# Two attentions of a gated block: score matmuls on 60 rows in alternating halves of the array, and softmax denominators from ScalarE's accumulator

## The chip, the cores and the metric

One core of a Trainium2 chip runs the whole program. The metric is the time of one execution on the device, in microseconds; a kernel's time is the median of its runs. Engines are named as the profile names them: PE is TensorE (PEld its weight loads), DVE is VectorE, ACT is ScalarE, POOL is GpSimd, SP is the engine whose queue issues most transfers.

## What is computed

The reference is a residual block over x, 16 batches of 128 tokens by 256 channels, in four stages. Only the two attentions are touched by the change:

```python
x = x + tanh(g_xattn[0]) * L0_xattn(layernorm(x), ctx, mask, mask, ...)   # first attention
x = x + tanh(g_ffn[0])   * L0_ffn(layernorm(x), ...)                      # experts, top 2 of 16
x = x + tanh(g_xattn[1]) * L1_xattn(layernorm(x), ctx, mask2, ...)        # second attention
x = x + tanh(g_ffn[1])   * L1_ffn(layernorm(x), ...)                      # experts, top 4 of 16

# first attention: the 128 "tokens" are the channels, 16 heads of 8; the 256 positions are attended
dot  = q^T k / sqrt(8) per head                 # 256 x 256
dot  = mask * dot - (1 - mask) * 1e6
out  = (softmax(dot) * mask) @ v
# second attention: 128 positions, 16 heads of 16, projections quantised to 8 bits
attn = softmax(q k^T / 4 + mask2);  o = attn @ v;  out = dyn_quant(o) @ quant(wo)
```

## The kernel before, in words

The four stages run one after the other. Each is a block in which every engine has its own program, written out by hand, and semaphores order them. The batch loop is unrolled four times (`U = 4`), and buffers indexed by `b.u` or `b.u % 2` rotate with it.

**First attention** (`attention0`). q and k are wanted exactly, but the scores run in bf16, so each of q and k is split into three bf16 parts (`split_qk` on POOL, L386 to L392). Six products of parts, 8 channels of a head each, make 48 rows; three rows for the row maximum and nine for the mask follow: 60 rows. SP moves them (`move_stacks`): it writes the parts to DRAM (L331), waits for them, loads the mask rows (L321) and then the product rows back in the stacked order (L346 into `qstk`, L347 into `kstk`). The even head of a pair lies on partitions 0 to 59, the odd head on 64 to 123. `qstk` holds both heads of a pair side by side; `kstk` has one column block for each head, in which the other head's partitions are zero, so that a matmul over all 128 rows picks one head. ACT fills the stacks with zeros at the start (L445, `fill_stacks`), and SP waits for that with the semaphore `zeroed`.

Two passes of scores are made. In the a-pass (`a_chunk`, L654) a chunk is one matmul of 512 columns: both heads of a pair for one half of the queries; 16 chunks make a batch, and DVE takes the maximum of each (`maxima`, L552), from two PSUM banks `psA` in turn. POOL splits the maxima into bf16 parts (`split_max`, L411 to L417), PE transposes them (`transpose_max`, L661), and ACT sends them through DRAM into the three maximum rows of `qstk`. In the b-pass (`b_chunk`, L672) a chunk is one head, two matmuls of 256 columns into one of two banks `psB`, and ACT takes the exponential of each chunk (L496). PE then weighs the values (`weigh`, L685, four column strips of 32 side by side; the denominators come from columns of ones), turns the result (L698), DVE normalises (L560 to L567), PE turns it back (L705), and DVE adds it to x (L573).

PE's program sets the order. In `quad` it issues b-chunk c of batch b and then a-chunk c of batch b+2, and puts other work between chunks: `weigh` in every second one, `project_qk` of batch b+4 (L633, L635) after chunk 9, `project_v` after chunk 13, `transpose_max` of batch b+1 after chunk 2 and `turn_raw` after chunk 6. A b-chunk waits for the exponential two chunks back and an a-chunk for the maximum two chunks back. The a-pass of a batch begins when its eight loads have landed (`stack_loaded`). DVE's program takes maxima of chunks 8 and 9, then `bias_qk` of batch b+4 (L534), then the next maxima, and normalises after chunk 7 of the following batch.

**Second attention** (`attention1`). PE makes the scores (L1217), DVE scales and masks them (L1081) and takes the maxima of all heads (L1088), ACT makes 16 exponentials of 128x128 a batch (L957), PE transposes them (L1227), ACT copies them out (L965), and `weigh_values` (L1241) multiplies each head's 128x128 by its values (`vpad`) and, in a second set of matmuls, by a block of ones (`onespad`), so that the denominators stand in the same layout as the numerators. DVE inverts the denominators, 128x256 (L1092), and multiplies (L1096); PE transposes the result to `psO` (L1250); DVE quantises it in a chain of six operations (`quantise`, L1101 to L1113); PE transposes (L1256), ACT copies (L970), PE projects (L1262), DVE scales (L1119), POOL adds the bias and x (L908, L911). The engines' programs are staggered: while batch b is quantised, scores are made for b+3, exponentials for b+2, and values weighed for b+1.

Of the kernel before, what the change touches and what calls it, by code (L numbers as in the profile page):

```python
# [15 lines left out]
P = 128  # L16
# [187 lines left out]
def attention0(nc, a, keep):  # L204
# [6 lines left out]
    with ExitStack() as ctx:  # L211
# [22 lines left out]
        kstk = m.sb("kstk", [P, U, H0, D], BF16)  # L234
# [26 lines left out]
        mcol_T, mcol_ready, zeros_made, zeroed, padded = m.sems("mcol_T mcol_ready zeros_made zeroed padded")  # L261
# [29 lines left out]

        @block.sync
        def _(sp):
# [144 lines left out]
        def _(act):  # L438
            act.wait_ge(mcol_T, 1)
            nc.scalar.activation(mcol[:].rearrange("p s b -> p (s b)"), psV[:, 0:2 * NB], ACT.Copy).then_inc(mcol_ready, 1)  # L440
            def fill_stacks(u):

                for stk in (kstk, qstk):
                    flat = stk[:, u].rearrange("p h t -> p (h t)").bitcast(F32).rearrange("p (n t) -> p n t", t=2 * D)
                    last = nc.scalar.activation(flat, zeros[:].unsqueeze(1).broadcast_to(list(flat.shape)), ACT.Copy)  # L445
                last.then_inc(zeroed, 1)

            act.wait_ge(zeros_made, 1)
            for u in range(U // 2):
                fill_stacks(u)  # L450

# [6 lines left out]
            for u in range(U // 2, U):  # L458
                fill_stacks(u)
# [51 lines left out]
        def _(dve):  # L511
# [107 lines left out]
        def _(pe):  # L619
# [25 lines left out]

            def a_chunk(b, c):
# [18 lines left out]
            def b_chunk(b, c):  # L665
# [1407 lines left out]
```

## Time and profile before

| | us |
|---|---|
| median of 3 runs | 1137.92 |
| lowest, highest | 1137.3, 1144.43 |
| the profiled execution, its own time | 1142.25 |
| its span, first to last instruction | 1140.3 |
| first attention, loop over batches, first to last exponential (L496) | 65.8 to 304.8 of the span |
| second attention, exponentials (L957) | 566.9 to 749.0 of the span |

The span is read from the profile of one execution; 1.95 us of that execution's time lie around it. Times in the rows are microseconds from the span's start.

### The profile page before, as it was taken

To read this page: it belongs to the slowest core of one execution; us is meant where nothing else is said; L and a number is where in the kernel's file an instruction comes from. 1 tells how busy PE (TensorE), PEld (TensorE's weight loads), DVE (VectorE), ACT (ScalarE), POOL (GpSimd) and SP (SyncE) were. 2 spreads that over 40 slices of the span, in tenths; PEclk is the share of its full clock that TensorE was granted. 3 is DMA by queue.
4 is the path that set the end of the run, shared out by engine and by line. 5 is a ranking of instruction groups with operands and counts; after the bars stand their busy time and mean duration, and the time that the engine had idled before them with its cause. 6 is when DMAs were issued, how large, how long until landed. Compare 5 with 4: busy or idle time off the path is not lost. (4 is left out here: it accounts for less than half of the span.)

```text
span 1140.3 us, 22153 instructions
## 1 busy us (share of the span) xinstructions
PE 834.9 (73%) x6402; PEld 579.6 (51%) x6403; DVE 797.2 (70%) x1995; ACT 545.4 (48%) x1224; POOL 510.1 (45%) x593
## 2 busy tenths in 40 slices
PE   2699999999772866701578999865329999999940
PEld 1234444443271654401246665545318999999930
DVE  7887788887258211237878898846796878888848
ACT  6045566666622533314256666641125656565522
POOL 5624244440013777732314344312145666667634
PEclk9589999999955999955899999975559999999985
DMA  6945646652061333341000000001922222222339
GB/s 233 184 108 109 134 111 132 134 119 53 3 217 36 99 101 101 105 158 42 7 15 22 14 14 14 0 2 61 420 120 70 91 88 90 90 83 97 83 103 302
DMA packets 107014, 113.04 MB, mean 99 GB/s; under 512 B 10704, under 2 KB 97632, under 8 KB 106208
## 3 DMA queue, kind: packets, MB, share of 16 engines
q1 hardware_dynamic: 91056, 76.46, 24.3%
q0 software_dynamic: 12288, 33.57, 9.6%
q10 hardware_dynamic: 3616, 2.36, 1.0%
q8 instruction: 25, 0.41, 0.2%
q14 instruction: 29, 0.24, 0.1%
HBM read 76.12 MB, written 36.24 MB: 99 GB/s over the span
## 5 line engine op out<-in xcount | busy, mean ns | idle before, releaser
L552 DVE TENSOR_REDUCE a_nm<-a_psA 128x2 f32<-128x512 f32 x256 | 168.0, 686 | 45.6 <-PE a_psA L654 43.1
L496 ACT ACTIVATE a_E<-a_psB 128x512 f32<-128x512 f32 x256 | 145.1, 597 | 95.7 <-PE a_psB L672 72.8
L1855 PEld LDWEIGHTS L_t_psG<-L_t_xT,L_t_wtile 128*128 128x128 f32 x1280 | 153.5, 193 | 14.1 <-issue 12.0
L1855 PE MATMUL L_t_psG<-L_t_xT,L_t_wtile 128*128 128x128 f32 x1280 | 159.1, 278 | 2.0 <-ACT L_t_xT L1683 1.9
L1653 POOL DMA_INDIRECT L_results<-L_t_y,L_target x128 | 127.4, 995 | 73.3 <-DVE L_t_y L1810 54.0
L1647 POOL DMA_INDIRECT L_t_x<-L_normed,L_source x128 | 124.6, 974 | 56.1 <-PE L_t_psX L1843 24.8
L654 PE MATMUL a_psA<-a_kstk,a_qstk 128*128 128x512 bf16 x256 | 105.6, 415 | 14.3 <-DMA a_kstk<-a_stack 10.8
L892 POOL TENSOR_TENSOR a_kexp<-a_kT,a_headmask 128x1024 f32<-128x1024 f32 x32 | 60.0, 1897 | 114.8 <-DVE a_kT L1064 114.8
L672 PE MATMUL a_psB<-a_qstk,a_kstk 128*128 128x256 bf16 x512 | 99.6, 279 | 4.5 <-ACT a_E L496 3.7
L1710 ACT ACTIVATE L_t_wtile<-L_wup 128x1024 f32 x80 | 83.6, 1046 | 23.1 <-issue 14.2
L1878 PE MATMUL L_t_psY<-L_wdown,L_t_h 128*128 x320 | 82.6, 381 | 1.6 <-DVE L_t_y L1810 1.1
L685 PE MATMUL a_psND<-a_E,a_vpad 128*32 128x256 f32 x1024 | 82.6, 395 | 0.1
L1783 DVE TENSOR_TENSOR L_t_biased<-L_t_psG,L_up_bias 128x512 f32<-128x512 f32 x80 | 55.3, 691 | 33.8 <-PE L_t_psG L1855 31.7
L957 ACT ACTIVATE a_E<-a_S,a_nmax 128x128 f32<-128x128 f32 x256 | 77.8, 390 | 0.0
L1775 DVE TENSOR_TENSOR L_t_glu<-L_t_psG,L_t_sig 128x96 f32<-128x96 f32 x48 | 12.4, 257 | 88.4 <-ACT L_t_sig L1695 88.4
L672 PEld LDWEIGHTS a_psB<-a_qstk,a_kstk 128*128 128x128 bf16 x512 | 36.6, 98 | 73.5 <-ACT a_E L496 41.7
L1217 PE MATMUL a_psS<-a_kexp,a_qT 128*128 128x512 f32 x128 | 65.3, 635 | 7.6 <-DVE a_S L1081 7.5
L1683 ACT ACTIVATE L_t_xT<-L_t_psX 128x256 f32<-128x256 f32 x128 | 48.6, 379 | 38.9 <-PE L_t_psX L1843 38.8
L1843 PE MATMUL L_t_psX<-ident,L_t_x 128*128 128x128 f32 x256 | 51.2, 283 | 17.4 <-DMA L_t_x<-L_normed,L_source 17.1
L1949 DVE SCALAR_TENSOR_TENSOR x<-L_c_rows,L_share,x 128x256 f32<-128x256 f32 x72 | 40.3, 632 | 31.8 <-DMA L_c_rows<-L_results 31.7
L1695 ACT ACTIVATE L_t_sig<-L_t_gate 128x256 f32<-128x256 f32 x80 | 33.4, 417 | 60.5 <-DVE L_t_gate L1787 60.5
L1878 PEld LDWEIGHTS L_t_psY<-L_wdown,L_t_h 128*128 128x128 f32 x320 | 54.5, 190 | 6.7 <-issue 2.6
(247 smaller groups left out, 1711.5 us busy)
## 6 DMA issues: line engine op xcount, KB each, us to landing
L_c_rows<-L_results SPq DMA_DIRECT2D x24, 512.0 KB, 4.7
a_stack<-a_hi SPq DMA_DIRECT2D x32, 192.0 KB, 2.5
a_qstk<-a_stack SPq DMA_DIRECT2D x32, 192.0 KB
a_kstk<-a_stack SPq DMA_DIRECT2D x32, 192.0 KB
a_stack<-a_mid SPq DMA_DIRECT2D x32, 128.0 KB, 2.2
L_normed<-L_r_xn SPq DMA_DIRECT2D x2, 2048.0 KB, 8.3
L_wdown<-in_L_down SPq DMA_DIRECT2D x1, 4096.0 KB, 35.0
L_wup<-in_L_up SPq DMA_DIRECT2D x1, 3072.0 KB, 15.8
```

The costliest lines, as they stand in the source:

```text
L496: nc.scalar.activation(E[:, c % 8], psB[c % 2][:], ACT.Exp, scale=SCALE0).then_inc(b_exp, 1)
L552: nc.vector.tensor_reduce(nm[:, v, c // 8, h:h + 2], psA[c % 2][:], AX.X, ALU.max, negate=True)\
L654: nc.tensor.matmul(psA[c % 2][:], qstk[:, b.u, p, tt * P:tt * P + P], kstk[:, b.u, 2 * p:2 * p + 2, :], start=True, stop=True).then_inc(a_ ...
L672: last = nc.tensor.matmul(psB[c % 2][:, st, :], kstk[:, b.u, h, st * P:st * P + P], qstk[:, b.u, h // 2, :], start=True, stop=True)
L685: last = nc.tensor.matmul(psND[v][32 * i:32 * i + 32, q // 2, :], vpad[:, b.u, st, head(4 * q + i), :], E[:, (4 * q + i) % 8, st, :], star ...
L957: last = nc.scalar.activation(E[:, v, h, :], S[:, v, h, :], ACT.Exp, bias=nmax[:, v, h:h + 1])
L1217: nc.tensor.matmul(psS[c % 2][:], qT[:, v, c // 2, :], kexp[:, v, 4 * c:4 * c + 4, :], start=True, stop=True).then_inc(scored, 1)
L1647: nc.gpsimd.indirect_dma_start(x[:, n % XB, :], None, cfg.normed, bass.IndirectOffsetOnAxis(ap=cfg.source[:, n:n + 1], axis=0))\
L1653: nc.gpsimd.indirect_dma_start(cfg.results, bass.IndirectOffsetOnAxis(ap=cfg.target[:, n:n + 1], axis=0), y[:, n % XB, :], None).then_inc( ...
L1710: nc.scalar.activation(wtile[:, b.u % 2], cfg.wup[:, bass.ds(e, 1)].rearrange("p o k f -> p (o k) f"), ACT.Copy)\
L1855: last = nc.tensor.matmul(psG[b.u][:, f * P:f * P + P], wtile[:, b.u % 2, k, f * P:f * P + P], xT[:, b.u % 2, k, :], start=(k == 0), stop= ...
L1878: last = nc.tensor.matmul(psY[v][:], hidden, cfg.wdown[:, bass.ds(e, 1), k, :], start=(k == 0), stop=(k == HT - 1))
```

## The change

In the first attention `kstk` gets one block for each pair of heads, as `qstk` has, and no zeros: each score matmul takes its 60 rows, on partitions 0 to 59 for an even head and 64 to 123 for an odd one (`rows_of`). An a-chunk is now two matmuls of 256 columns for two heads of the same half; its order (`chunk`) is such that it lies on the half opposite to the b-chunk that goes with it. PE issues the four matmuls of a pair of chunks alternately: b, a, b, a; both chunks' waits stand ahead of the first. The zero fills and their semaphore go. The maxima are written with a step of two.

In the second attention each exponential also writes the sum of its row to `den` (ScalarE's accumulator output). The matmuls with ones go. `normalise` becomes `collect`: it inverts 128x16 denominators once the exponentials are done, and copies the numerators out. The multiplication by the inverse moves behind the transpose, to the head of `quantise`, which now has seven operations, of which the maximum and the first rounding read SBUF instead of PSUM. The exponentials of batch b+2 wait, in addition, for the inverse of batch b.

```diff
-        kstk = m.sb("kstk", [P, U, H0, D], BF16)
+        kstk = m.sb("kstk", [P, U, H0 // 2, D], BF16)
+        def rows_of(e):
+            return slice(HALF * e, HALF * e + ROWS + MAXROWS + MASKROWS)
+        def chunk(c):
+            q, k = c // 4, c % 4
+            return q // 2, 1 - q % 2, k
...
-                    for w, dst in ((0, qstk[r1:r2, b.u]), (1, kstk[r1:r2, b.u, e::2, :])):
+                    for w, dst in ((0, qstk[r1:r2, b.u]), (1, kstk[r1:r2, b.u])):
...
-                    sp.wait_ge(zeroed, b.u + 1)
                     load_maskrows(b)
...
-                    sp.dma_start(kstk[r0:r1, b.u, e::2, :], rows[1, e]).then_inc(stack_loaded[b.u], 16)
+                    sp.dma_start(kstk[r0:r1, b.u], rows[1, e]).then_inc(stack_loaded[b.u], 16)
...
-            act.wait_ge(zeros_made, 1)
-            for u in range(U // 2):
-                fill_stacks(u)
...
-                    h = 2 * (c % 8)
-                    nc.vector.tensor_reduce(nm[:, v, c // 8, h:h + 2], psA[c % 2][:], AX.X, ALU.max, negate=True)\
-                        .then_inc(a_max, 1)
+                    tt, e, k = chunk(c)
+                    nc.vector.tensor_reduce(nm[:, v, tt, 4 * k + e:4 * k + e + 3:2], psA[c % 2][:], AX.X, ALU.max,
+                                            negate=True).then_inc(a_max, 1)
...
+            def a_half(b, c, x):
+                tt, e, k = chunk(c)
+                r, p = rows_of(e), 2 * k + x
+                done = nc.tensor.matmul(psA[c % 2][:, x, :], qstk[r, b.u, p, tt * P:tt * P + P], kstk[r, b.u, p, :],
+                                        start=True, stop=True)
+                if x:
+                    done.then_inc(a_scores, 1)
...
-                tt, p = c // 8, c % 8
-                nc.tensor.matmul(psA[c % 2][:], qstk[:, b.u, p, tt * P:tt * P + P], kstk[:, b.u, 2 * p:2 * p + 2, :],
-                                 start=True, stop=True).then_inc(a_scores, 1)
+                for x in range(2):
+                    a_half(b, c, x)
...
-            def b_chunk(b, c):
+            def b_and_a(b, c, n2):
                 if c == 0:
                     pe.wait_ge(max_loaded[b.u], b.t * 32 + 32)
                 pe.wait_ge(b_exp, b.after(16, c - 1 + EXP_FREE))
+                if n2:
+                    if c == 0:
+                        pe.wait_ge(stack_loaded[n2.u], n2.t * 128 + 128)
+                    pe.wait_ge(a_max, n2.after(16, c - 1))
                 h = head(c)
+                r = rows_of(h % 2)
                 for st in range(2):
-                    last = nc.tensor.matmul(psB[c % 2][:, st, :], kstk[:, b.u, h, st * P:st * P + P],
-                                            qstk[:, b.u, h // 2, :], start=True, stop=True)
-                last.then_inc(b_scores, 1)
+                    done = nc.tensor.matmul(psB[c % 2][:, st, :], kstk[r, b.u, h // 2, st * P:st * P + P],
+                                            qstk[r, b.u, h // 2, :], start=True, stop=True)
+                    if st:
+                        done.then_inc(b_scores, 1)
+                    if n2:
+                        a_half(n2, c, st)
```

And in the second attention:

```diff
-            nc.gpsimd.memset(onespad[:].rearrange("p e d -> p (e d)"), 0.0).then_inc(padded, 1)
...
                         act.wait_ge(e_T, b.after(4, -4))
+                        act.wait_ge(den_inv, b.after(1, -1))
                 for h in range(4 * c, 4 * c + 4):
-                    last = nc.scalar.activation(E[:, v, h, :], S[:, v, h, :], ACT.Exp, bias=nmax[:, v, h:h + 1])
+                    last = nc.scalar.activation(E[:, v, h, :], S[:, v, h, :], ACT.Exp, bias=nmax[:, v, h:h + 1],
+                                                accum_out=den[:, v, h:h + 1])
...
-            def normalise(b):
+            def collect(b):
+                v = b.u % 2
+                dve.wait_ge(exp_done, b.after(1, 1))
+                nc.vector.reciprocal(rden[:, v, :], den[:, v, :]).then_inc(den_inv, 1)
                 dve.wait_ge(av_done, b.after(2, AV_FREE + 2))
-                nc.vector.reciprocal(rden[:], psND[:, 1]).then_inc(den_inv, 1)
-                dve.wait_ge(den_inv, b.after(1, 1))
                 if not known_first(b, 1):
                     dve.wait_ge(o_T, b.after(1, 0))
-                nc.vector.tensor_tensor(oT[:], psND[:, 0], rden[:], ALU.mult).then_inc(o_ready, 1)
+                nc.vector.tensor_copy(oT[:], psN).then_inc(o_ready, 1)
...
                 dve.wait_ge(o_T, b.after(1, 1))
-                nc.vector.tensor_reduce(omax[:, v:v + 1], psO, AX.X, ALU.max, apply_absolute_value=True).then_inc(o_step, 1)
+                dve.wait_ge(den_inv, b.after(1, 1))
+                nc.vector.tensor_tensor(o[:, v, :].rearrange("p (h d) -> p h d", d=HD1),
+                                        psO.rearrange("p (h d) -> p h d", d=HD1),
+                                        rden[:, v, :].unsqueeze(2).broadcast_to([P, H1, HD1]), ALU.mult).then_inc(o_step, 1)
+                dve.wait_ge(o_step, b.after(6, 1))
+                nc.vector.tensor_reduce(omax[:, v:v + 1], o[:, v, :], AX.X, ALU.max, apply_absolute_value=True)\
+                    .then_inc(o_step, 1)
...
                 for e in range(2):
-                    for w in range(2):
-                        for i in range(4):
-                            h = 8 * o + 2 * i + e
-                            lhsT = onespad[:, e, :] if w else vpad[:, b.u, h, :]
-                            last = nc.tensor.matmul(psND[32 * i:32 * i + 32, w, o, :], lhsT, ET[:, h, :],
-                                                    start=(o == 0 and e == 0 and w == 0), stop=(o == 1 and e == 1),
-                                                    skip_group_check=True)
+                    for i in range(4):
+                        h = 8 * o + 2 * i + e
+                        last = nc.tensor.matmul(psN[32 * i:32 * i + 32, o, :], vpad[:, b.u, h, :], ET[:, h, :],
+                                                start=(o == 0 and e == 0), stop=(e == 1), skip_group_check=True)
```

## Rows read from the trace of the kernel before

**Rows 1.** The page, busy time of each engine over the span

```profile
PE 834.9 (73%) x6402; PEld 579.6 (51%) x6403; DVE 797.2 (70%) x1995; ACT 545.4 (48%) x1224; POOL 510.1 (45%) x593
```

**Rows 2.** Stretches: length, busy (instructions) PE, PEld, DVE, ACT, POOL; clock, DMA

```profile
162.00:270.00 108.00, 103.19 (x892) 49.62 (x892) 87.57 (x159) 68.19 (x128) 41.96 (x70) 1.00 0.60 126
640.00:680.00 40.00, 36.34 (x355) 24.50 (x355) 35.43 (x67) 25.77 (x76) 15.63 (x12) 1.00 0.05 15
```

**Rows 3.** Timeline of PE: start, length, line, tiles, how many, [idle before <-releaser]

```profile
199.34 0.64 PE L685 MATMUL a_psND<-a_E,a_vpad 128*32 128x256 f32 x8
199.91 0.39 PE L672 MATMUL a_psB<-a_qstk,a_kstk 128*128 128x256 bf16 x2
200.14 0.38 PE L654 MATMUL a_psA<-a_kstk,a_qstk 128*128 128x512 bf16 x1
200.36 0.38 PE L672 MATMUL a_psB<-a_qstk,a_kstk 128*128 128x256 bf16 x2
```

**Rows 4.** Timelines of PE, DVE and SP: from one wait for a stack to the next

```profile
192.90 0.39 PE L654 MATMUL a_psA<-a_kstk,a_qstk 128*128 128x512 bf16 x1 [0.52 <-DMA a_kstk<-a_stack]
...
202.54 0.47 DVE L534 SCALAR_TENSOR_TENSOR a_qk<-a_psQK,a_bq,a_mask_all 128x256 f32<-128x256 f32 x1
...
208.84 0.41 SPq L331 DMA_DIRECT2D a_stack<-a_hi  x1
...
217.53 0.33 SPq L347 DMA_DIRECT2D a_kstk<-a_stack  x1
...
223.48 0.39 PE L654 MATMUL a_psA<-a_kstk,a_qstk 128*128 128x512 bf16 x1 [0.25 <-DMA a_kstk<-a_stack]
```

**Rows 5.** Timeline of DVE: three maxima in a row

```profile
204.25 1.87 DVE L552 TENSOR_REDUCE a_nm<-a_psA 128x2 f32<-128x512 f32 x3
```

**Rows 6.** Timeline of PE: projection, transpose of the maxima's parts, next projection

```profile
200.79 0.59 PE L633 MATMUL a_psQK<-a_xn,a_wq 128*128 x2
...
209.99 0.27 PE L661 MATMUL a_psV<-ident_bf,a_nmparts 128*128 128x128 bf16 x2
...
215.96 0.59 PE L633 MATMUL a_psQK<-a_xn,a_wq 128*128 x2
```

**Rows 7.** Timelines of ACT and SP at the start: last zero fill, first load of mask rows

```profile
25.76 1.04 ACT L445 ACTIVATE a_qstk<-a_zeros 128x1024 f32<-128x1024 f32 x1
...
31.56 0.41 SPq L321 DMA_DIRECT2D a_qstk<-a_maskrows  x1
```

**Rows 8.** Timelines of DVE, ACT and PE in one step of the second attention

```profile
650.58 1.76 DVE L1092 RECIPROCAL a_rden<-a_psND 128x256 f32<-128x256 f32 x1 [1.03 <-PE a_psND L1241]
...
657.21 0.38 ACT L970 ACTIVATE a_qoT<-a_psX 128x256 bf16<-128x256 bf16 x1 [2.90 <-PE a_psX L1256]
...
659.29 0.60 ACT L965 ACTIVATE a_ET<-a_psE 128x512 f32<-128x512 f32 x1 [0.34 <-PE a_psE L1227]
660.81 0.60 ACT L965 ACTIVATE a_ET<-a_psE 128x512 f32<-128x512 f32 x1 [0.92 <-PE a_psE L1227]
...
661.71 0.40 PE L1241 MATMUL a_psND<-a_ET,a_onespad 128*32 128x128 f32 x8
661.92 0.40 PE L1241 MATMUL a_psND<-a_ET,a_vpad 128*32 128x128 f32 x8
...
662.61 1.76 DVE L1092 RECIPROCAL a_rden<-a_psND 128x256 f32<-128x256 f32 x1 [1.09 <-PE a_psND L1241]
...
664.88 0.44 PE L1250 MATMUL a_psX<-ident,a_oT 128*128 128x128 f32 x2 [0.35 <-DVE a_oT L1096]
```

**Rows 9.** Groups of instructions on ACT: busy us, mean ns of one | idle before

```profile
L957 ACT ACTIVATE a_E<-a_S,a_nmax 128x128 f32<-128x128 f32 x256 | 77.8, 390 | 0.0
...
L440 ACT ACTIVATE a_mcol<-a_psV 128x32 f32<-128x32 f32 x1 | 0.2, 197 | 1.0 <-PE a_psV L623 1.0
```

**Rows 10.** Stretches: after a stall of 2.65 us, and a stage with PE 75% busy

```profile
130.00:134.00 4.00, 3.53 (x24) 1.48 (x28) 1.98 (x3) 1.57 (x3) 0.00 (x0) 0.70 0.61 184
380.00:420.00 40.00, 29.82 (x159) 22.51 (x157) 9.00 (x35) 16.59 (x68) 30.48 (x32) 1.00 0.33 102
```

More of the change, by code:

```diff
@@ L440, in _ @@
             nc.scalar.activation(mcol[:].rearrange("p s b -> p (s b)"), psV[:, 0:2 * NB], ACT.Copy).then_inc(mcol_ready, 1)
[L441 to L446, printed above, removed]
-            act.wait_ge(zeros_made, 1)
-            for u in range(U // 2):
-                fill_stacks(u)
             act.wait_ge(mask_step, 5)
@@ L457, in _ @@
             last.then_inc(maskrows_made, 1)
-            for u in range(U // 2, U):
-                fill_stacks(u)
             act.sem_inc(b_exp, EXP_FREE)
@@ L710, in quad @@
                 for i in range(4):
-                    b_chunk(b, 4 * q + i)
-                    if not b.ahead(2).known_past(NB):
-                        a_chunk(b.ahead(2), 4 * q + i)
+                    b_and_a(b, 4 * q + i, None if b.ahead(2).known_past(NB) else b.ahead(2))
                     between(i)
@@ L808, in attention1 @@
         ET = m.sb("ET", [P, H1, P])
-        rden, oT = m.sb("rden", [P, KT, P]), m.sb("oT", [P, KT, P])
+        rden, oT = m.sb("rden", [P, 2, H1]), m.sb("oT", [P, KT, P])
+        o = m.sb("o", [P, 2, D])
         omax, so, rso = (m.sb(n, [P, 2]) for n in ("omax", "so", "rso"))
@@ L872, in _ @@
             nc.gpsimd.memset(headmask[:], 1.0).then_inc(padded, 1)
-            nc.gpsimd.memset(onespad[:].rearrange("p e d -> p (e d)"), 0.0).then_inc(padded, 1)
             nc.gpsimd.memset(vpad[:].rearrange("p u h d -> p (u h d)"), 0.0).then_inc(padded, 1)
-            pool.wait_ge(padded, 3)
-            for e in range(2):
-                nc.gpsimd.memset(onespad[:, e, HD1 * e:HD1 * e + HD1], 1.0)
+            pool.wait_ge(padded, 2)
             nc.gpsimd.affine_select(out=headmask[:], in_=headmask[:], compare_op=ALU.is_ge, fill=0.0, base=0,
                                     pattern=[[-HD1, 8]], channel_multiplier=1).then_inc(padded, 1)
-            pool.wait_ge(padded, 4)
+            pool.wait_ge(padded, 3)
             nc.gpsimd.affine_select(out=headmask[:], in_=headmask[:], compare_op=ALU.is_ge, fill=0.0, base=HD1 - 1,
@@ L1047, in _ @@
             dve.wait_ge(swb_gated, 1)
-            dve.wait_ge(padded, 4)
+            dve.wait_ge(padded, 3)
             def scale_q(b):
@@ L1100, in quantise @@
                 dve.wait_ge(o_T, b.after(1, 1))
-                nc.vector.tensor_reduce(omax[:, v:v + 1], psO, AX.X, ALU.max, apply_absolute_value=True).then_inc(o_step, 1)
-                dve.wait_ge(o_step, b.after(5, 1))
+                dve.wait_ge(den_inv, b.after(1, 1))
[5 more added lines that the diff above has]
+                    .then_inc(o_step, 1)
+                dve.wait_ge(o_step, b.after(6, 2))
                 nc.vector.tensor_scalar(so[:, v:v + 1], omax[:, v:v + 1], 1.0 / 127.0, QEPS, ALU.mult, ALU.max)\
                     .then_inc(o_step, 1)
-                dve.wait_ge(o_step, b.after(5, 2))
+                dve.wait_ge(o_step, b.after(6, 3))
                 nc.vector.reciprocal(rso[:, v:v + 1], so[:, v:v + 1]).then_inc(o_step, 1)
-                dve.wait_ge(o_step, b.after(5, 3))
-                nc.vector.tensor_scalar(oround[:], psO, rso[:, v:v + 1], ROUND, ALU.mult, ALU.add).then_inc(o_step, 1)
-                dve.wait_ge(o_step, b.after(5, 4))
+                dve.wait_ge(o_step, b.after(6, 4))
+                nc.vector.tensor_scalar(oround[:], o[:, v, :], rso[:, v:v + 1], ROUND, ALU.mult, ALU.add).then_inc(o_step, 1)
+                dve.wait_ge(o_step, b.after(6, 5))
                 nc.vector.tensor_scalar(oround[:], oround[:], ROUND, 127.0, ALU.subtract, ALU.min).then_inc(o_step, 1)
-                dve.wait_ge(o_step, b.after(5, 5))
+                dve.wait_ge(o_step, b.after(6, 6))
                 dve.wait_ge(qo_T, b.after(1, QO_FREE - 1))
@@ L1137, in _ @@
                     score(scored_b, range(4))
-            normalise(b0)
+            collect(b0)
             def step(b):
@@ L1151, in step @@
                 if not n1.known_past(NB):
-                    normalise(n1)
+                    collect(n1)
             all_batches(dve, step)
@@ L1175, in _ @@
             pe.wait_ge(qx_ready, 1)
-            pe.wait_ge(padded, 4)
+            pe.wait_ge(padded, 3)
             def transpose_inputs(b):
```

6 lines of the change are left out of this document (3 added, 3 removed).

## The prediction

> **What bounds the kernel now.** The page comes first: no engine is busy for three quarters of the span [rows 1], so each stage has to be read by itself. The busy times by stretch come second [rows 2]. In the first attention (162 to 270) PE is busy 103.19 of 108 us, 96%, at the full clock, DVE 81%, ACT 63%, and the DMA engines 60%. In the second (640 to 680) PE has 91%, DVE 89%, ACT 64%. By that view both are PE's. The timelines come third, and they say something more: at the beginning of an a-pass PE waits for its stack to land, 0.52 us at 192.90 and 0.25 us at 223.48 [rows 4]. So a chain of transfers is already nearly as late as PE. The two waits are 30.58 us and two batches apart, 15.29 us a batch. In a batch PE is then busy for 14.6 us, DVE for 12.4 and ACT for 9.7.
>
> **First attention, what the pairing can save.** A b-chunk of two matmuls starts 0.23 us ahead of the a-chunk behind it, and that 0.22 us ahead of the next [rows 3]. If a and b run side by side on the two halves, a pair takes 0.23 instead of 0.45: 16 times 0.22 is 3.5 us a batch, and PE falls from 14.6 to 11.1 us. No row shows two row halves at once. The nearest row is the weighing, in which matmuls on four column strips stand: eight of them take 0.57 us from start to the next chunk [rows 3], where eight one after another at 0.115 (half of a b-chunk) would take 0.92. So strips do run beside each other, and I take the full 0.22; the bounds are 0.22 and 0.
>
> The DVE would then be the busiest, at 12.4 us, and a batch could save 2.9 us. I don't count that, because of the chain [rows 4]. It runs: wait for a stack ends at 192.90; ten chunks later the projection for four batches on is made, and its bias starts on DVE at 202.54 (9.64 us); POOL splits q and k; SP writes the parts from 208.84 on, waits for them, loads mask rows and stacks, the last issued at 217.53 and done by 217.86; they land at 223.48. From the bias to the landing are 20.94 us. The change leaves them as they are: the same bytes in the same 512-byte runs, the same POOL operations, the same issues. Only the 9.64 us get shorter. In them DVE takes ten maxima at 0.62 (three in 1.87 [rows 5]), 6.2 us, and normalises. That takes 1.1 us at most: 12.4 less 16 maxima (9.9) less two biases of 0.47 leaves 1.6 for the normalising and two additions. With 0.4 for the first chunk's matmuls that is 7.7 us. PE's ten pairs, ACT's exponentials and DVE hand over through two banks each, and I add 0.6 for it: 8.3 us. A batch becomes (20.94 + 8.3) / 2 = 14.6 us and saves 0.67. Twelve batches carry a projection: 8 us. Of the last four, two still have an a-pass and no loads to make; there I count 1.5 us each, about half of PE's 3.5. The last two have no a-pass and keep their time. Sum: 11 us less. The bounds are 31 less (the chain gives way) and 10 more (in the rivals).
>
> A second loop is close behind: from projection to the transpose of the maxima's parts 9.20 us (bias, split of q and k, split of the maxima on POOL), and from there to the next projection 5.97 [rows 6], 15.2 in all. The second part holds seven chunks and shortens in the same proportion (8.3/9.64) to 5.1: 14.3 us, just not last.
>
> **The other edits there.** The zero fills end on ACT at 26.80, and SP comes to its first mask rows at 31.56 [rows 7]: they are hidden with 4.8 us to spare, and leaving them and their semaphore out gives nothing. The 32 a-chunks before the loop go through DVE, which takes the same maxima; each has one weight load more. Bounds: nothing, or half a b-chunk each, 3.7 us; I take nothing, since the second matmul of a b-chunk hides its own load today. In the loop the b-chunk now also stands behind the waits for the maximum and, at chunk 0, for the stack. Behind it on PE wait all later chunks, and ACT for the exponentials; ACT has 5 us a batch to spare, so I count 0.
>
> A rule of the Trainium skill speaks against the change. The rows show that a group of eight weighings takes 0.57 us where its columns would take 0.22, two rounds of four strips at the b-chunk's pace [rows 3]; 0.35 us go in and out of the strips, 0.17 a change. The page TensorEngine Tiling (Array Packing), section Key Properties, says that a change of tiling mode, not of the tile alone, drains the engine; by it the projections and transposes, which keep 128 rows, now pay it too. The second rival gives its time.
>
> **Second attention.** A step takes 12.03 us, from one inversion to the next (650.58 and 662.61 [rows 8]).
> - PE: four groups with ones go, each 0.21 (661.71 to 661.92): 0.86 with the last one's end. PE waits 0.35 for the product at 664.88, behind an inversion of 1.76 us that no longer stands there. 12.03 - 0.86 - 0.35 = 10.8 us.
> - DVE: idle 1.09, so busy 10.9. The inversion goes (1.76 and a gap of 0.03) and one of a sixteenth of the elements comes: between 0.11 (in proportion) and 0.4, I take 0.25. A multiplication of 128x256 from PSUM is added, 0.47 as the bias of that shape [rows 4]; copy for multiplication is even, and two reads from SBUF instead of PSUM I count at nothing. 9.9 us: not last.
> - ACT: idle 2.90 + 0.34 + 0.92, so busy 7.87. The 2.90 are spare. The 0.34 stay, and of the 0.92 half a group of weighings (0.43) goes: 8.70 us plus 16 times the accumulator's price x. No row shows x. The exponentials take 390 ns each and follow each other at 304 (77.8 us for 256), so 86 ns overlap [rows 9]. Below, x is 0. Above, it is a separate instruction as long as the shortest on ACT, 197 ns [rows 9], that overlaps with neither neighbour: 0.28. If it overlaps as the others do it is 0.11, if only the one overlap is gained that it also costs, 0.20. I take 0.15: 8.70 + 2.4 = 11.1 us.
>
> ACT then ends last, 0.3 ahead of PE, and a step saves 0.93; over twelve full steps 11 us. The last three steps lose the inversion from their path, some 1.5 us in all after the longer exponentials at the end; the exponentials of the first two batches cost about as much more ahead of the loop. The new wait holds up all 16 exponentials of b+2, and behind them ACT's copies, for which PE waits. It ends with an inversion that DVE makes in its own gap before the weighing ends, 1.2 us long after the change; I count 0, at most 0.5 a step. The memset that goes on POOL lies far ahead of its use. Sum: 11 us less; bounds 17 less (x up to 0.12, PE last) and 19 more (x of 0.28).
>
> **The sum.** 22 us less. The profiled execution, 1142.25 of which 1140.3 are the span, would be 1120; it lies 4.3 above the median of the runs, so the forecast is 1137.9 - 22 = 1116.
>
> **The rivals.**
> 1. *The pairing passes through to DVE.* For it: PE is 96% busy. Against: the waits for the stack. If the loads land earlier, a batch takes 12.4 + 0.6 = 13.0, 2.3 less; twelve of them and 3 give 31, with the second attention 42: 1096.
> 2. *Changes of tile.* Eight changes a batch are new (two each around the transposes of maxima, of the raw result and back, one at each of two projections), 1.4 us of PE at 0.17. Five of them lie in the 9.64 us: 0.9 us more, (20.94 + 9.2) / 2 = 15.1, a saving of 0.2 a batch. First attention 5 less, in all 16: 1122.
> 3. *The halves run one after another*, so that the change doesn't do what it says, and changes of tile come on top. PE then has 14.6 + 1.4 = 16.0 us a batch, 0.7 more; over 14 batches 10 more, with the second attention 1 less: 1137.
> 4. *The accumulator makes ACT the bound* (the slower side). With x = 0.28 a step takes 8.70 + 4.5 = 13.2, 1.2 more over twelve steps; with the ends some 5 more, 19 in all, against 11 less in the first: 1146. It decides from x = 0.21, where a step is back at 12.03.
> 5. *The clock.* After a stall of 2.65 us the four us from 130 on had a granted clock of 0.70, a mixture of the levels 1.2 and 2.4 GHz, and lost about 1.2 us by it [rows 10]. If the wait for the stack does that in every batch, the loss comes into the 9.64 us, the first attention gains nothing, and 1127 is left. Against it: the stretch from 380 on, in which PE also stands still for a quarter of the time, kept 1.00, all of it at 2.4 GHz [rows 10].
>
> **How the numbers follow.** Forecast 0.47, rivals 0.10, 0.15, 0.08, 0.15 and 0.05. A measurement of this kernel can tell about 1%, 11.4 us: faster means below 1126.5. Of the forecast 0.43 lies there, all of the first rival and 0.11 of the second: 0.64. Slower are 0.03 of the third, 0.07 of the fourth and 0.02 of the fifth: 0.12. The rest, 0.24, is within 1%. The forecast's own range is 1106 to 1127. The range to hold 8 times in 10 goes from just under the first rival, 1094, to the fourth, 1146.
>
> **What would show it.** Right: PE's busy time in the first attention falls to about 11 us of a batch of 14.6, a- and b-matmuls start a few tens of ns apart, and the wait ahead of an a-pass names the stack's transfer and grows to 2 us or more; in the second, ACT's wait ahead of its copy for the projection (2.90) is nearly gone and a step takes 10.8 to 11.1. Wrong: batches of 13 us without that wait (rival 1); PE still 95% busy (2, 3); exponentials with their sums 0.5 us apart or more (4); a clock under 0.9 in the loop (5).

## The result, and the profile after

The changed kernel takes 1130.1 us, median of six runs (1128.2 to 1131.9), against 1141.2 of the kernel before (six runs): a ratio of 0.9895, 95% interval 0.9878 to 0.9912. That is 11 us less by the medians and 12 by the ratio, where 22 were forecast. The forecast of 1116 was subtracted from 1137.9, the median shown then; 3.3 of the distance is that median. The profiled execution took 1128.2, of which 1126.5 are the span. It is the fastest of its six, and the profiled one of the kernel before (1142.25) lies 1 above its median, so the two traces differ by 3 us more than the medians do.

The page's busy times after, to set beside [rows 1], and the two stretches of [rows 2]:

```profile
PE 801.7 (71%) x6146; PEld 541.8 (48%) x6147; DVE 779.0 (69%) x2011; ACT 559.5 (50%) x1472; POOL 509.1 (45%) x590
```

```profile
162.00:270.00 108.00, 92.37 (x1032) 36.35 (x1032) 89.06 (x161) 70.57 (x132) 41.11 (x66) 0.98 0.57 118
640.00:680.00 40.00, 34.29 (x297) 22.35 (x294) 33.57 (x69) 32.09 (x128) 20.24 (x16) 1.00 0.06 16
```

In the first attention PE's share fell from 96 to 86%, and DVE (82%), ACT (65%) and the transfers moved by little: PE's time became idle time. In the second ACT rose from 64 to 80%. The stages' ends say where the time went. The last addition to x of the first attention ends at 304.7 instead of 310.2, 5.5 less. From the first exponential of the second attention (562.2, before 566.9) to the end of its last projection on PE (762.4, before 776.5) it is 9.4 less. The rest is 1 longer.

The timeline of the changed kernel's first attention, PE, ACT, DVE and SP, answers [rows 3, 4]:

```profile
188.48 0.28 PE L680 MATMUL a_psB<-a_qstk,a_kstk 60*128 60x256 bf16 x1 [1.23 <-DMA a_kstk<-a_stack]
...
192.38 0.28 PE L680 MATMUL a_psB<-a_qstk,a_kstk 60*128 60x256 bf16 x1 [0.81 <-DVE a_nm L547]
...
193.60 0.66 PE L709 MATMUL a_psND<-ident,a_raw 128*128 128x128 f32 x4
194.19 0.28 PE L680 MATMUL a_psB<-a_qstk,a_kstk 60*128 60x256 bf16 x1
194.19 0.28 PE L645 MATMUL a_psA<-a_kstk,a_qstk 60*128 60x256 bf16 x1
194.31 0.27 PE L680 MATMUL a_psB<-a_qstk,a_kstk 60*128 60x256 bf16 x1
...
190.63 0.36 ACT L460 ACTIVATE a_nmT<-a_psV 48x256 bf16<-48x256 bf16 x1
191.17 0.37 ACTq L462 DMA_DIRECT2D a_maxrows<-a_nmT  x1
191.66 1.09 ACT L491 ACTIVATE a_E<-a_psB 128x512 f32<-128x512 f32 x2 [0.66 <-PE a_psB L680]
...
188.94 2.52 DVE L547 TENSOR_REDUCE a_nm<-a_psA 128x2 f32<-128x512 f32 x4 [1.12 <-PE a_psA L645]
191.64 0.69 DVE L547 TENSOR_REDUCE a_nm<-a_psA 128x2 f32<-128x512 f32 x1 [0.18 <-PE a_psA L645]
192.84 0.69 DVE L547 TENSOR_REDUCE a_nm<-a_psA 128x2 f32<-128x512 f32 x1 [0.51 <-PE a_psA L645]
193.74 0.69 DVE L547 TENSOR_REDUCE a_nm<-a_psA 128x2 f32<-128x512 f32 x1 [0.20 <-PE a_psA L645]
194.65 0.69 DVE L547 TENSOR_REDUCE a_nm<-a_psA 128x2 f32<-128x512 f32 x1 [0.22 <-PE a_psA L645]
195.25 0.35 DVE L555 RECIPROCAL a_rden<-a_psND 128x32 f32<-128x32 f32 x1
...
196.54 1.29 DVE L547 TENSOR_REDUCE a_nm<-a_psA 128x2 f32<-128x512 f32 x2 [0.15 <-issue]
197.75 0.47 DVE L529 SCALAR_TENSOR_TENSOR a_qk<-a_psQK,a_bq,a_mask_all 128x256 f32<-128x256 f32 x1
...
204.04 0.41 SPq L340 DMA_DIRECT2D a_stack<-a_hi  x1
...
209.34 0.35 SPq L330 DMA_DIRECT2D a_qstk<-a_maskrows  x1
...
211.14 0.32 SPq L354 DMA_DIRECT2D a_qstk<-a_stack  x1
...
218.87 0.28 PE L680 MATMUL a_psB<-a_qstk,a_kstk 60*128 60x256 bf16 x1 [1.34 <-DMA a_kstk<-a_stack]
...
219.10 0.27 PE L680 MATMUL a_psB<-a_qstk,a_kstk 60*128 60x256 bf16 x1
```

A b- and an a-matmul begin together (194.19), the next two 0.12 later, and a pair of chunks takes 0.23 (218.87 to 219.10): the halves do run side by side. But the wait ahead of a batch's first pair (1.23 at 188.48, 1.34 at 218.87) still names the stack. The two are 30.39 us and two batches apart, before 30.58 [rows 4]. From the wait's end to the bias (188.48 to 197.75) are 9.27, before 9.64; from the bias to the landing 21.12, before 20.94. In the chain SP issues its writes from 204.04 on, stands still until 209.34, then issues four loads of mask rows, and only at 211.14 the first load of a stack. Over the whole loop PE's waits for a stack add up to 11.3 us; in the kernel before they were 8.3, with 2.55 at 97.0 and 2.65 at 130.5, far longer than the two of [rows 4].

One row has to be read with care: the 0.81 at 192.38 is put down to a maximum. Chunk 5 waits for the maximum of chunk 3, over since 191.46 (four from 188.94), and for the exponential of chunk 3. That one starts at 191.66, behind a copy (190.63) and a transfer's issue (191.17), and ends 0.1 ahead of the pair. What the pair's common waits change is that a late maximum now also holds up the b-chunk of its pair; behind a late exponential the a-chunk stood before too, as it came after the b-chunk in PE's order.

The second attention of the changed kernel, groups on ACT over ten steps, then the timeline of one step, to set beside [rows 8, 9]:

```profile
L965 ACT ACTIVATE a_E<-a_S,a_nmax 128x128 f32<-128x128 f32 x160 | 61.7, 388 | 1.9 <-DVE a_rden L1102 1.9
L965 ACT ACTIVATION_READ_ACCUMULATOR a_E<-a_S,a_nmax 128x1 f32 x160 | 30.1, 188 | 0.0
...
L979 ACT ACTIVATE a_qoT<-a_psX 128x256 bf16<-128x256 bf16 x10 | 3.8, 384 | 10.0 <-PE a_psX L1269 10.0
```

```profile
644.70 0.24 DVE L1102 RECIPROCAL a_rden<-a_den 128x16 f32<-128x16 f32 x1
...
644.97 0.40 ACT L965 ACTIVATE a_E<-a_S,a_nmax 128x128 f32<-128x128 f32 x1 [0.54 <-DVE a_rden L1102]
...
645.28 0.19 ACT L965 ACTIVATION_READ_ACCUMULATOR a_E<-a_S,a_nmax 128x1 f32 x1
645.37 0.39 ACT L965 ACTIVATE a_E<-a_S,a_nmax 128x128 f32<-128x128 f32 x1
...
645.76 0.39 ACT L965 ACTIVATE a_E<-a_S,a_nmax 128x128 f32<-128x128 f32 x1
...
648.07 0.36 ACT L949 ACTIVATE a_qxT<-a_psTQ 128x256 bf16<-128x256 bf16 x1
...
648.48 0.39 PE L1204 MATMUL a_psTQ<-a_qwT,a_qxT 128*128 128x256 bf16 x2 [1.14 <-ACT a_qxT L949]
...
652.19 0.28 PE L1269 MATMUL a_psX<-ident_bf,a_qo 128*128 128x128 bf16 x2
...
652.50 0.39 ACT L979 ACTIVATE a_qoT<-a_psX 128x256 bf16<-128x256 bf16 x1 [0.99 <-PE a_psX L1269]
...
655.71 0.24 DVE L1102 RECIPROCAL a_rden<-a_den 128x16 f32<-128x16 f32 x1
...
656.24 0.39 ACT L965 ACTIVATE a_E<-a_S,a_nmax 128x128 f32<-128x128 f32 x1
```

The accumulator is read by an instruction of its own, 188 ns long. It lies beside its neighbours, but these no longer overlap each other: exponentials follow each other at 0.385 (645.37, 645.76), before at 0.304 [rows 9]. So the price x is 0.08, not 0.15. In return PE waits for ACT's copy of the projection's input (648.07, then PE at 648.48), ACT waits 0.99 a step for the quantised result (652.50), and in every second step ACT waits 0.27 or 0.54 for the inversion (0.54 at 644.97). A step takes 11.53 (mean of ten), before 12.09, forecast 11.1.

### The profile page after: what moved, and what is told of

It is laid out like the page before. It is cut to its first block and busy times, and to the rows that moved or that the text cites. A ratio compares the mean times of both kernels' runs of the same rounds, so it can differ in the third digit from the quotient of the medians.

```text
span 1126.5 us, 22030 instructions
## 1 busy us (share of the span) xinstructions
PE 801.7 (71%) x6146; PEld 541.8 (48%) x6147; DVE 779.0 (69%) x2011; ACT 559.5 (50%) x1472; POOL 509.1 (45%) x590
## 5 line engine op out<-in xcount | busy, mean ns | idle before, releaser
L680 PE MATMUL a_psB<-a_qstk,a_kstk 60*128 60x256 bf16 x512 | 97.2, 282 | 29.9 <-DMA a_kstk<-a_stack 11.3
L645 PE MATMUL a_psA<-a_kstk,a_qstk 60*128 60x256 bf16 x512 | 105.3, 300 | 5.9 <-DVE a_nm L547 3.3
L965 ACT ACTIVATE a_E<-a_S,a_nmax 128x128 f32<-128x128 f32 x256 | 98.8, 389 | 2.4 <-DVE a_rden L1102 2.4
L680 PEld LDWEIGHTS a_psB<-a_qstk,a_kstk 60*128 60x128 bf16 x512 | 31.3, 95 | 109.8 <-issue 40.1
L1233 PE MATMUL a_psS<-a_kexp,a_qT 128*128 128x512 f32 x128 | 67.9, 656 | 7.2 <-DVE a_S L1090 7.0
```

The source lines that it names most:

```text
L645: done = nc.tensor.matmul(psA[c % 2][:, x, :], qstk[r, b.u, p, tt * P:tt * P + P], kstk[r, b.u, p, :], start=True, stop=True)
L680: done = nc.tensor.matmul(psB[c % 2][:, st, :], kstk[r, b.u, h // 2, st * P:st * P + P], qstk[r, b.u, h // 2, :], start=True, stop=True)
L965: last = nc.scalar.activation(E[:, v, h, :], S[:, v, h, :], ACT.Exp, bias=nmax[:, v, h:h + 1], accum_out=den[:, v, h:h + 1])
L1233: nc.tensor.matmul(psS[c % 2][:], qT[:, v, c // 2, :], kexp[:, v, 4 * c:4 * c + 4, :], start=True, stop=True).then_inc(scored, 1)
```

## The experiments

Differences between kernels below are differences of their ratios to the kernel before, times 1141 us. "Batch" is the mean of twelve, from the first b-matmul of the second batch to that of the fourteenth; "x" is the end of the last addition to x in the first attention; "step" the mean of ten in the second.

| kernel | median | ratio, 95% | batch | x | step |
|---|---|---|---|---|---|
| before | 1141.2 | | 15.66 | 310.2 | 12.09 |
| changed | 1130.1 | 0.9895 (0.9878 to 0.9912) | 15.25 | 304.7 | 11.53 |
| e1_first_only | 1140.9 | 0.9994 (0.9983 to 1.0006) | 15.37 | 306.2 | 12.09 |
| e2_second_only | 1130.9 | 0.9905 (0.9880 to 0.9930) | 15.76 | 310.6 | 11.55 |
| e3_rows_early | 1120.1 | 0.9810 (0.9784 to 0.9835) | 14.66 | 297.8 | 11.55 |
| e4_before_rows_early | 1132.4 | 0.9922 (0.9896 to 0.9947) | 14.86 | 298.7 | 12.09 |
| e6_proj_earlier | 1117.3 | 0.9790 (0.9774 to 0.9806) | 14.37 | 294.6 | 11.54 |
| e7_den4 | 1126.9 | 0.9871 (0.9853 to 0.9889) | 15.53 | 308.1 | 11.35 |
| e8_qx_early | 1122.3 | 0.9837 (0.9819 to 0.9855) | 15.33 | 305.8 | 10.84 |
| e9_all | 1107.5 | 0.9694 (0.9671 to 0.9718) | 14.39 | 295.2 | 10.74 |
| e10_no_sums | 1122.3 | 0.9825 (0.9797 to 0.9853) | 15.46 | 306.6 | 11.15 |
| e11_adjacent | 1119.6 | 0.9778 (0.9747 to 0.9809) | 14.58 | 307.5 | 10.73 |
| e12_readmax_sp | 1105.3 | 0.9667 (0.9643 to 0.9691) | 14.38 | 293.7 | 10.74 |
| e13_no_pairing | 1111.2 | 0.9742 (0.9717 to 0.9766) | 14.84 | 298.5 | 10.73 |
| e14_half_max | 1100.3 | 0.9640 (0.9612 to 0.9668) | 14.20 | 286.5 | 10.74 |

**The two halves alone.** Each run takes one attention function from the changed kernel and the other from the kernel before.

> The first attention as changed, the second as before. The prediction gave it 11 us less than before, the rival of the tile changes 5 less. If the two halves of the change add up, the two traces give 5.5 less (the last addition to x of the first attention lies at 304.7 instead of 310.2). If the first attention's change costs or gives something in the stages behind it, it is another number than 5.5 by over 1.5 us.

> The second attention as changed, the first as before. The prediction gave it 11 us less than before. By the two traces it is 9 less, if the halves add up. The theory that the accumulator is the price that was mis-sized (0.15 forecast) expects exponentials 0.45 us apart or more; the rival theory (the step is a loop through ACT and PE, with the accumulator cheap) expects them under 0.40 apart and PE waiting about 1 us a step for ACT's copy for the projection.

The second attention alone gives 10.8 us of the 12 that both give; the first alone 0.7 (1.9 less to 0.7 more). In the first run's trace its own stage is 4.0 shorter, and the stages behind it are longer by as much. The experts' stages, whose code is the same in every run of the table, differ by up to 1.9 and 2.7 us between traces: 256.6 to 258.4 us from x to the first exponential of the second attention, and 360.2 to 362.9 behind the second attention. So where those 3 us are is not settled. Five traces have the first attention as changed (the changed kernel, e1_first_only, e7_den4, e8_qx_early, e10_no_sums) and end it at 304.7 to 308.1; two have it as before and end it at 310.2 and 310.6. In the traces the pairing thus gives 2 to 6 us, 4 by the means, and 5.5 is near the upper end. In e2_second_only the exponentials are 0.385 apart: the accumulator is cheap.

**The chain out of the way, with and without the pairing.**

```diff
+                else:
+                    sp.wait_ge(b_scores, b.after(H0, H0 * (1 - U)))
+                load_maskrows(b)
                 sp.wait_ge(stack_written, b.after(96, 96))
                 sp.sem_inc(parts_moved, 1)
-                if not first_turn(b):
-                    sp.wait_ge(b_scores, b.after(H0, H0 * (1 - U)))
-                    load_maskrows(b)
```

> The changed kernel, but SP loads a batch's mask rows while the parts' writes are under way, instead of behind their landing; the same loads, in another order. Theory A (the chain of transfers sets the first attention): the chain loses the 1.8 us of the four issues in every two batches, a batch falls from 15.25 us until something else is last, by the batches that had no wait for the stack at 14.4 to 14.5; thirteen batches by 0.8 are 9 to 10 us less than the changed kernel. Theory B (changes of tile size and the hand-over between TensorE and DVE set it): a batch stays at 15.0 or more, and it is under 3 us less.

> The same edit on the kernel before. There TensorE is busy 14.6 of a batch of 15.3 to 15.7, so by theory A only its waits for the stack can go: 8.3 us in the whole stage at most, and a batch stays at 15.2 or more. If instead the chain alone set the time in both kernels, both edits would give the same gain.

On the changed kernel it gives 9.7 us, as theory A expected, on the kernel before 8.9. The two are equal within their intervals. The second is about the 8.3 of that kernel's waits for the stack, of which its trace keeps 0.1; but its batch falls to 14.86, below the 15.2 of the expectation. Of the 11.3 of the changed kernel 4.3 are left. So the chain came last in both kernels. The stretch 100 to 200 of both runs, columns as in [rows 2], e4_before_rows_early first:

```profile
100.00:200.00 100.00, 97.04 (x840) 48.93 (x853) 84.81 (x156) 64.07 (x119) 44.42 (x65) 1.00 0.62 129
```

```profile
100.00:200.00 100.00, 87.96 (x980) 35.55 (x980) 86.54 (x158) 66.17 (x122) 45.16 (x68) 1.00 0.64 132
```

Without the pairing PE is now the bound, 97%; with it PE has 88%, DVE 87%, and a batch is just 0.2 shorter. Between these two runs x differs by 0.9, and the time by 12.8, of which the second attention alone is 10.8: the pairing is worth 1 to 2 us here.

**Is it the opposite halves that save?** The run with the mask rows early, and in `chunk`:

```diff
-            return q // 2, 1 - q % 2, k
+            return q // 2, q % 2, k
```

> The changed kernel with the mask rows loaded early, so that the chain is out of the way; besides, the a-matmuls use the same half of the array as the b-matmuls beside which they are issued, not the opposite one. If the opposite halves are what lets a and b run side by side, TensorE needs 0.22 us more for each of 16 pairs, its 12.8 us of a batch become 16.3, and a batch rises from 14.5 to 16 or more: some 20 to 25 us above the run with the mask rows early alone. If the pairing is worth nothing because other things set the batch, it stays within 3 us of that run.

At the full clock a batch takes 16.05 (batches 6 to 12), 1.4 above the run with opposite halves: as expected, the halves are what saves, 0.2 us a pair and more than the batch can use. It is also what the third rival counted for halves that run one after another, 16.0. The run's time says something else: 1142.6 to 1189.0 in four executions. In the trace, of the one that took 1189.0, TensorE stayed at the granted clock of 0.50, 1.2 GHz, far into the loop, 28.1 us a batch:

```profile
80.00:150.00 70.00, 70.00 (x366) 31.21 (x362) 33.39 (x57) 25.52 (x45) 18.98 (x28) 0.50 0.35 76
150.00:190.00 40.00, 40.00 (x205) 17.98 (x205) 19.99 (x34) 14.95 (x28) 7.33 (x12) 0.50 0.36 64
190.00:210.00 20.00, 19.70 (x173) 9.73 (x171) 14.88 (x28) 11.27 (x21) 7.69 (x11) 0.94 0.49 98
210.00:300.00 90.00, 88.26 (x817) 45.81 (x810) 71.54 (x127) 55.05 (x103) 38.53 (x60) 1.00 0.56 121
```

PE was busy 70.00 of 70 us at 0.50; the clock rose after 190 without a rest before it. The changed kernel has a little of this at the loop's start: in the four us from 68 on it is granted 0.50, before 1.00, and its first batch takes 14.8 instead of 14.1; in other traces of the same two codes it takes 14.6 to 15.5 and 14.6.

**What is last behind the chain.** Projection and bias one chunk earlier, with the mask rows early; then e9_all, the four edits together (the two of the second attention stand below); and on e9_all three lone groups of transposes moved to a weighing, the maxima's loads moved from ACT's program to SP's, the pairing undone, and half the maxima. The edits of e6_proj_earlier, e11_adjacent (likewise for the other two groups), e12_readmax_sp and e14_half_max:

```diff
-                    if project and i == 1:
+                    if project and i == 0:
                         project_qk(n4)
...
-                    maxima(n2, (8, 9))
+                    maxima(n2, (8,))
                 if not n4.known_past(NB):
                     bias_qk(n4)
...
-                    if i == 2 and last is not None:
+                    if i == 3 and last is not None:
                         turn_raw(last)
...
             def step(b):
+                if not b.ahead(1).known_past(NB):
+                    read_max(b.ahead(1))
                 if not b.ahead(4).known_past(NB):
                     move_stacks(b.ahead(4))
...
-  psA[c % 2][:], AX.X, ALU.max,
+  psA[c % 2][:, :, 0:P], AX.X, ALU.max,
```

> The changed kernel with the mask rows loaded early, and the projection of q and k and its bias one chunk earlier. Theory A' (with the stack's chain relieved, the second loop sets a batch: projection, split on POOL, transpose of the maxima's parts, then seven chunks to the next projection): the second loop loses one chunk, 0.6 to 0.7 us, a batch falls from 14.5 to 13.9 or so, twelve of them give 6 to 8 us. Theory B' (TensorE and DVE handing the maxima over set 14.5): the POOL waits of 0.2 to 0.4 go, a batch stays within 0.2, and the gain is under 3 us.

> The changed kernel with the four earlier edits together: mask rows early, projection one chunk earlier, four buffers for the denominators, ScalarE's copy for the projection behind four exponentials. If the edits act on different waits they add up: 12.8 less in the first attention and 7.9 plus 3.3 in the second, 24 less than the changed kernel, about 1106. If the two edits of the second attention shorten the same loop, the step ends at TensorE's or DVE's own work, 10.5 to 10.8, and it is 1108 to 1112.

> The run with the four edits, and TensorE's three lone groups of transposes in each batch of the first attention (of the maxima's parts, of the raw result, and back) moved by one chunk to stand right ahead of a weighing, so that three fewer pairs of chunks are left and entered again. If the changes of tile size set a batch, three of them at 0.1 to 0.2 us go: 0.3 to 0.6 a batch, 5 to 8 us less than the run with the four edits. If the hand-overs between TensorE, DVE and ScalarE set it, it is within 2 us, or slower where a transposed result is now late.

> The run with the four edits, and the two loads of the maxima's rows of each batch issued by SP instead of ScalarE, whose exponentials stood still for 1.37 us behind their issue. Since each pair of chunks waits for the exponential and for the maximum of two chunks before, the theory of the hand-overs expects 0.3 to 0.5 us a batch from it, 4 to 7 us less than the run with the four edits. If DVE's own work and the second loop set the batch, it is within 2 us.

> The four edits without the pairing: the first attention as before (full stacks, a- and b-matmuls one after another), with the mask rows early and the projection one chunk earlier, and the second attention of the run with the four edits. TensorE then has its 14.6 to 14.95 us a batch as in the run of the kernel before with the mask rows early, against 14.5 in the run with the four edits. If the pairing is worth only what is between these, it is 3 to 6 us slower than the run with the four edits, 1111 to 1114; if the pairing is worth TensorE's whole 3.5 us a batch as soon as the chain is out of the way, it would be 20 us or more slower; if the longer stretch at 1.2 GHz at the loop's start eats the rest, it is even.

> The run with the four edits, but DVE takes each maximum over the first half of the keys only, so that its 16 reductions a batch have half the elements (this leaves out half of the maximum; the quotient does not depend on which number is subtracted). If what sets 14.5 us a batch is DVE with its hand-over (12.6 us busy of 14.5), a batch falls by 1 us or more, to 13.5 or less, and the time by 12 us or more; if it is TensorE and ScalarE, with the changes of tile size, or the second loop through POOL, a batch stays at 14.2 to 14.5, and the time within 4 us.

The earlier projection gives 2.3 us and 0.3 a batch: theory B' by the time, though the waits for POOL are gone. e9_all is 22.9 us below the changed kernel, close to the sum, and with e12_readmax_sp the fastest that leaves nothing out. Fewer changes of tile size do not help: the batch is 0.2 longer, not 0.3 to 0.6 shorter. In the trace most of what this run is slower (9.6 us by the ratios) came at the loop's end, where the granted clock fell; the trace is of an execution of 1120.7, and two of the six took 1112.5 and 1113.6. Stretches of e11_adjacent, then e9_all:

```profile
270.00:278.00 8.00, 7.17 (x72) 2.67 (x68) 1.32 (x4) 6.02 (x12) 0.99 (x4) 1.00 0.02 5
278.00:286.00 8.00, 6.88 (x42) 2.18 (x40) 0.42 (x1) 4.14 (x8) 0.00 (x0) 0.61 0.01 3
286.00:294.00 8.00, 8.00 (x49) 2.74 (x49) 0.84 (x3) 4.54 (x9) 0.00 (x0) 0.50 0.01 2
```

```profile
278.00:286.00 8.00, 7.80 (x80) 2.73 (x76) 0.98 (x3) 7.05 (x14) 0.00 (x0) 1.00 0.01 2
```

SP's issues change nothing in a batch; the 3 us by the ratios are within their intervals, against the 4 to 7 expected of the hand-overs. Halving DVE's reductions takes 0.2 off a batch, where over 1 was expected if DVE set it: PE's waits for the maxima fall from 8.3 to 2.3 us between 80 and 290, but waits of up to 1.74 for the stack come back, 5.4 in all. (Its other 4 us come ahead of the loop, whose first b-matmul is at 61.6 instead of 65.9.) So at 14.4 the chain, DVE and the hand-overs lie within 0.2 us of each other; which one is last in which batch these runs leave open. Undoing the pairing costs 5.5 us there by the ratios (0.9742 against 0.9694, whose intervals just overlap), 3.6 by the medians and 3.3 by x. That is in the range expected: 3 to 6 us are its worth with both edits of the chain made.

**Second attention.** Four buffers for the denominators (ACT then waits for an inversion two batches older); the copy for the projection after four exponentials; and no accumulators:

```diff
-        den = m.sb("den", [P, 2, H1])
+        den = m.sb("den", [P, U, H1])
...
-                    if c == 1 and more[4]:
+                    if c == 0 and more[4]:
                         evacuate_inputs(b.ahead(4))
...
-  bias=nmax[:, v, h:h + 1], accum_out=den[:, v, h:h + 1])
+  bias=nmax[:, v, h:h + 1])
```

> The changed kernel with four buffers for the denominators instead of two, so that ScalarE's exponentials no longer stand behind the inversion of the batch before. In the changed kernel every second step ScalarE waits 0.54 us there, and steps alternate between 11.0 and 11.8. If that wait is on the path, the long steps fall to 11.3 and it is 3 us less than the changed kernel (0.25 a step); if not, within 1 us, and the step finds another wait.

> The changed kernel, but ScalarE copies the transposed input for the projection behind four exponentials instead of behind eight. Theory L (the step is a loop through two engines: eight exponentials, the copy, TensorE from the projection to the transposes of the quantised result, ScalarE's copies of the exponentials): the copy comes 1.5 us earlier, ScalarE's wait of 0.99 a step goes, and a step falls from 11.5 to 10.5 to 10.8: 8 to 12 us less. Theory X (the busiest single engine sets the step, ScalarE with its sums read out, as the prediction had it): the order makes no difference, within 2 us.

> The changed kernel without the accumulators: the exponentials write no sums, and the denominators are a constant 1 set once, so that the division is by 1; all else is issued as before. Theory L (eight exponentials stand in the loop that sets a step, at 0.08 us each for the sum): a step falls by 0.65, from 11.5 to 10.9, and the time by 7 to 8 us. If the sums lie beside other work, it is under 2 us; if ScalarE as a whole set the step, sixteen of them count, 1.3 a step and 15 us.

The order of one copy is worth 0.69 a step and 6.6 us, a little short of the 8 to 12 of theory L; a single engine as the bound would have given nothing. ACT's wait for the quantised result goes from 10.0 us in ten steps to 0.1, and the wait for the inversion grows. Groups on ACT of e8_qx_early:

```profile
L965 ACT ACTIVATE a_E<-a_S,a_nmax 128x128 f32<-128x128 f32 x172 | 66.4, 388 | 7.8 <-DVE a_rden L1102 7.8
...
L979 ACT ACTIVATE a_qoT<-a_psX 128x256 bf16<-128x256 bf16 x10 | 3.7, 367 | 0.1
```

With four buffers a step is 0.18 shorter, 2.7 us (3 expected; the intervals of the two ratios overlap, so it is the step that shows it). Without sums it is 0.38 and 8.0 us in all: they are on the path, though by less than the 0.65 a step of theory L. Every second step is then 10.64, as most are in e9_all; what sets that length was not tested.

## Why the prediction was wrong

- **The two halves side by side**: right, though not in full size. A pair takes 0.23, and on one half a batch is slower by 1.4. But PE's busy time falls from 14.6 to 13.0 us of a batch (92.37 of 108 us), not to about 11; how much of the rest is changes of tile was not separated.
- **The chain is what ends last**: right, and more so than said. I took PE as the bound and the chain as nearly as late, from waits of 0.52 and 0.25; all of them together were 8.3 us, and the kernel before loses as much time as the changed one when the chain is relieved. The wait ahead of an a-pass did not grow to 2 us or more but to 1.2 to 1.4 in the stretch of [rows 4].
- **9.64 becomes 8.3**: this step failed. It is 9.27. The normalising (1.1) and the first matmuls (0.46, counted 0.4) are as said, the ten maxima take 6.4 instead of 6.2, since one that stands alone takes 0.69, and I gave 0.6 to the handing over. DVE's waits for it in this stretch are 1.3 (0.18, 0.51, 0.20, 0.22 and 0.15). In the kernel before they were 1.5, so the faster pairs took only 0.2 off them:

```profile
194.87 1.29 DVE L552 TENSOR_REDUCE a_nm<-a_psA 128x2 f32<-128x512 f32 x2 [0.25 <-PE a_psA L654]
196.53 0.69 DVE L552 TENSOR_REDUCE a_nm<-a_psA 128x2 f32<-128x512 f32 x1 [0.37 <-PE a_psA L654]
197.47 0.69 DVE L552 TENSOR_REDUCE a_nm<-a_psA 128x2 f32<-128x512 f32 x1 [0.25 <-PE a_psA L654]
198.58 0.69 DVE L552 TENSOR_REDUCE a_nm<-a_psA 128x2 f32<-128x512 f32 x1 [0.42 <-PE a_psA L654]
199.45 0.69 DVE L552 TENSOR_REDUCE a_nm<-a_psA 128x2 f32<-128x512 f32 x1 [0.18 <-PE a_psA L654]
```

PE's freed time became waits for ACT and DVE, 16.8 us over the loop, where the kernel before had 3.7, all for ACT. That this comes of the common waits ahead of each pair is argued; no run has the pairing without them. In the stretch of [rows 4] two batches fall only from 30.58 to 30.39, 0.1 a batch. The mean over twelve batches is 0.41 instead of 0.67, 4.9 in all instead of 8, and 4.1 of this come from the second to the sixth batch (81.9 us before, 77.8 after), where the kernel before has its waits of 2.55 and 2.65; the sum was made without these. Besides, the start of the loop loses 1.0 and its end gains 1.7 instead of 3: 5.5 in the trace. In the time of the first attention alone, 0.7.
- **Changes of tile** (second rival): its 5 less in the first attention are what the trace shows, but not for its reason. The Trainium skill, TensorEngine Tiling (Array Packing), Key Properties, says that a change of mode drains TensorE. Of that the rows show a little: four transposes take 0.59 to the next pair (193.60 to 194.19) where it was 0.43 in the kernel before, the weighing 0.57 as before [rows 3]. Moving three such groups next to a weighing did not shorten a batch.
- **The clock** (fifth rival): its number lies nearest, nothing gained in the first attention and 11 in the second, but that is luck. Three of seven waits for the stack (2.08, 2.12 and 1.56 us) are followed by a stretch at a granted clock of 0.50 (read at 98 to 100, 160 to 162 and 266 to 268), in the kernel before two of six. The two batches from such a wait to the next (30.48 and 30.30) are no longer than those from a wait at the full clock (30.90 and 30.39), so no cost of it shows there.
- **Second attention**: 11 forecast, 10.8 measured (9.4 in the two traces), from other terms: the agreement is luck. The accumulator costs 0.08 (mis-sized at 0.15). With it the sum of ACT is 10.0 and PE's 10.8 would be last; measured are 11.53. What failed is reading the step off each engine's sum. The step is a loop through two engines: eight exponentials and the copy (3.5), PE from the projection to the transposes (4.0), ACT's copies (3.7). In e9_all, where this loop is shorter, a step does reach 10.74. In the trace the eleven steps from the second inversion to the thirteenth gave 6.7 us, those after them 3.9, where 1.5 were counted, and the beginning cost 1.2. The new wait, counted 0, cost 0.2 a step.

## What to carry to other kernels

Add up the waits for a transfer over the whole loop before judging the chain by two of them: the rows had 0.52 and 0.25 us beside an engine that was 96% busy, the loop 8.3. Where they add up, move something out of the transfer's chain first: four issues in another order gave 9 us on either kernel, and the pairing, for all of PE's freed time, 1 to 6. An engine's sum of busy time bounds a step from below and no more; follow one step round all the engines before a saving is counted. Two waits ahead of one group of instructions let a stall of either hold up both streams; what that cost here was not tested by itself.

## What was not expected of the hardware

A TensorE that is busy without a pause can stay at 1.2 GHz: 70.00 of 70 us busy, granted 0.50, with matmuls on 60 rows of one half. ScalarE's read of the accumulator, 188 ns long, adds 81 ns to exponentials that followed each other at 304 ns.
